# A two-layer graph network on one core: messages in four PSUM banks instead of two, and the rank chain cut into small pieces

## What was changed

`message_bank` and the waits get a ring of eight messages in banks 2 to 5 for chunks 0, 2 and 3; chunk 1 keeps four in banks 2 and 3. DVE's loops in chunks 0 and 2 are written out, since the bank of a tile no longer repeats from group to group. DVE's parts of the rank chain for chunks 2 and 3 are cut into pieces at steps 1, 2, 3, 5, 8, 12 to 17, 21 and 22 (the last two lie in group 6); PE's `step_tiles` goes from 15 to 18; the taking of places goes four steps later on PE (4, 10, 16) and on DVE (7, 13, 19), the last one two later. `keys` for chunk 2 goes from group 5 to group 8. All operations stay the same in kind, size and number.

```diff
-        def message_bank(u):
-            return bank[2 + u // 2 % 2][:, u % 2 * D:(u % 2 + 1) * D]
+        def message_bank(m, t):
+            pair = t // 2 + (T // 2 if m == NS - 1 else 0)
+            return bank[2 + pair % (2 if m == 1 else 4)][:, t % 2 * D:(t % 2 + 1) * D]
+
+        def message_ring(m, t):
+            return RING if m == 1 or m == 2 and t < RING else 2 * RING
...
             def rank_chain(s, u):
-                if u == 1:
-                    block_edges(s)
-                if u == 6:
-                    order_keys(s)
-                if u == 12:
-                    begin_blocks(s)
-                if u == 18:
-                    step_tiles(s)
+                if 1 <= u <= 3:
+                    block_edges(s, u - 1)
+                if u == 5:
+                    order_keys(s, 0)
+                if u == 8:
+                    order_keys(s, 1)
+                if 12 <= u <= 17:
+                    begin_blocks(s, u - 12)
+                if u == U + 1:
+                    step_tiles(s, 0)
+                if u == U + 2:
+                    step_tiles(s, 1)
...
             def place_side(s):
                 def side(i, u):
-                    if u in (3, 9, 15):
-                        take_places(s, i * 3 + (u // 6 - (TU + 1) * 3))
+                    if i == TU + 1:
+                        rank_chain(s, U + u)
+                    if u in (7, 13, 19):
+                        take_places(s, (i - TU - 1) * 3 + u // 6 - 1)
+                    if s == CH and i == TU + 3 and u == 1:
+                        keys(s)
                 return side
...
-                message_group(m, 0, first=True, sort=sort, side=side)
-                with dve.Fori(1, TU) as i:
-                    message_group(m, i, sort=sort, side=side)
+                for i in range(TU):
+                    message_group(m, i, first=i == 0, sort=sort, side=side)
                 message_group(m, TU, sort=sort, side=chain_side(m + 2) if rank else None)
                 side = place_side(m + 2) if rank else None
-                with dve.Fori(TU + 1, SI) as i:
+                for i in range(TU + 1, SI):
                     message_group(m, i, sort=sort, side=side)
...
-                if u % 2 == 0 and not (first and m == 0 and u < RING):
-                    pe.wait_ge(s_acc, i * U + (u + 3 - RING + m * T))
-                TE.matmul(message_bank(u), oh_m[:, u % OR, :], rows[:, u, :],
+                ring = message_ring(m, i * U + u)
+                if u % 2 == 0 and i * U + u + m * T >= ring:
+                    pe.wait_ge(s_acc, i * U + u + 3 - ring + m * T)
+                TE.matmul(message_bank(m, i * U + u), oh_m[:, u % OR, :], rows[:, u, :],
                           start=True, stop=True).then_inc(s_msg, 1)
...
-                    if u == 15:
+                    if u == 18:
                         step_tiles(s)
-                if TU < i < SI and u in (0, 6, 12):
+                if TU < i < SI and u in (4, 10, 16):
                     spread_places(s, (i - TU - 1) * 3 + u // 6)
-                if i == SI and u == 0:
+                if i == SI and u == 2:
                     spread_places(s, PAIRS - 1)
```

More of the change, by code:

```diff
@@ new lines, in block_edges @@
+            def block_edges(s, piece=None):
+                count_ahead(s, piece)
+                if piece in (None, 2):
+                    if s < CH:
+                        tile_counts()
+                    V.tensor_scalar(diag[:, :], ident_q[:, :], ahead[0:NB, CC - 1:CC], None,
+                                    ALU.mult).then_inc(s_diag, 1)
+            def rank_chain(s, u):
+                if 1 <= u <= 3:
[10 more added lines that the diff above has]
+                    step_tiles(s, 1)
@@ new lines, in order_keys @@
+            def order_keys(s, piece=None):
+                if piece in (None, 0):
+                    late = 2.0 ** 20 if s >= CH else 0.0
+                    iota_q = iota_q16[0:NB, 0:3, :].rearrange("p a q -> p (a q)")
+                    V.tensor_scalar(order_row[:, :], iota_q, float(NB - 1), late, ALU.is_equal, ALU.mult)
+                    step(V.tensor_scalar(order_col[:, :], part[0:NB, :], float(NB - 1), late, ALU.is_equal, ALU.mult))
+                    V.tensor_tensor(order_row[:, :], order_row[:, :], iota_q, ALU.add)
+                    step(V.tensor_tensor(order_col[:, :], order_col[:, :], part[0:NB, :], ALU.add))
+                if piece in (None, 1):
+                    dve.wait_ge(s_keyrow, s)
+                    V.scalar_tensor_tensor(key_row[:, :], RANK[0:NB, 208:208 + KP], 32.0, order_row[:, :], ALU.mult, ALU.add)
+                    step(V.scalar_tensor_tensor(key_col[:, :], ahead[0:NB, CC - 1:CC], 32.0, order_col[:, :],
+                                                ALU.mult, ALU.add))
+                    step(V.tensor_scalar(fewer[:, :], key_row[:, :], key_col[:, 0:1], None, ALU.is_gt))
+                    own = ahead[0:NB, CC - 1:CC] if s >= CH else col_f[0:NB, 0:1]
+                    V.tensor_scalar(lie_before[:, :], fewer[:, :], own, None, ALU.mult).then_inc(s_fewer, 1)
@@ new lines, in step_tiles @@
+            def step_tiles(s, piece=None):
+                k = s - CH
+                if piece in (None, 0):
+                    dve.wait_ge(s_tilerow, s + 1)
+                    V.tensor_scalar(tile_off[s % (NS - 1)][:, :], RANK[0:1, 0:T], -float(D), float((NB - 1) * D), ALU.mult, ALU.min)
+                    V.tensor_tensor(step_tile, iota_t16[0:1, :], RANK[0:1, T:2 * T], ALU.add)
+                    for h in range(2):
+                        n = steps_of(h)
+                        last = V.tensor_scalar(tile_col[0:n, h:h + 1], RANK[0:n, 2 * T + h:2 * T + h + 1], part[0:n, 0:1],
+                                               float(h * P), ALU.add, ALU.add)
+                    if s == NS - 1:
+                        V.tensor_scalar(done_row[:, :], RANK[0:1, 448:448 + NB], float(P), None, ALU.mult)
+                        V.tensor_scalar(done_off[:, :], RANK[0:1, 448:448 + NB], float(D), None, ALU.mult)
+                    step(last)
+                if piece in (None, 1):
+                    step(V.tensor_scalar(slot_off[k][:, :], step_tile, float(k * TG), None, ALU.add))
+                    for h in range(2):
+                        n = steps_of(h)
+                        V.tensor_scalar(at_tile[k][0:n, h, :], iota_t16[0:n, 0:TG], tile_col[0:n, h:h + 1], None, ALU.is_equal)
+                    step(V.tensor_scalar(slot_off[k][:, :], slot_off[k][:, :], RR - 1, D.bit_length() - 1,
+                                         ALU.bitwise_and, ALU.logical_shift_left))
+                    V.sem_inc(s_tileoff, 1)
@@ L924, in accumulate @@
                 dve.wait_ge(s_acc, t + (s * T + 1))
-                V.tensor_tensor(acc[:, ds(off, D)], acc[:, ds(off, D)], message_bank(u), ALU.add).then_inc(s_acc, 1)
+                V.tensor_tensor(acc[:, ds(off, D)], acc[:, ds(off, D)], message_bank(s, t), ALU.add).then_inc(s_acc, 1)
             def message_group(m, i, first=False, last=False, sort=False, side=None, summed=None, after=None):
@@ L977, in side @@
                     rank_chain(s, u)
-                    if s == CH and u == 3:
-                        keys(s)
                 return side
```

115 lines of the change are left out of this document (43 added, 72 removed).

## The computation

```python
edge_index = jnp.stack([src, dst])
h = jnp.maximum(_layernorm(x, axis=-1), 0.0)
# layer 0: support = h @ W0; out[dst] += support[src] * edge_weight; + bias
x = x + _L0_gnn_ref(h, src, dst, edge_weight, L0_gnn_weight, L0_gnn_bias)
h = jnp.maximum(_layernorm(x, axis=-1), 0.0)
# layer 1: xt = h @ W1[0..7]; out[src] += xt[edge_type, dst]; relu(out + bias)
x = x + _L1_gnn_ref(h, edge_index, edge_type_8, L1_gnn_weight, L1_gnn_bias)
```

## The kernel as it stood

| | us |
|---|---|
| median of 3 runs | 1305.94 (1303.9 to 1307.88) |
| the profiled execution | 1309.25, of it the span 1307.5 |
| first sum of chunk 0 / 1 / 2 / 3 | 174.6 / 473.9 / 809.2 / 1056.7 |
| last sum of chunk 3 | 1303.0 |

### One profiled run, no edit

The page is one execution under the profiler, slowest core; times in us unless marked ns, Lnnn a source line. Parts: engine busy times, 40 slices in busy tenths (PEclk is TensorE's granted clock), DMA queues, the critical chain, the costliest instruction groups (busy, mean ns, idle before and its releaser), DMA issues.

```text
span 1307.5 us, 24085 instructions
## 1 busy us (share of the span) xinstructions
PE 1022.4 (78%) x5311; PEld 732.6 (56%) x5311; DVE 990.9 (76%) x3416; ACT 752.1 (58%) x2039; POOL 908.0 (69%) x921
## 2 busy tenths in 40 slices
PE   5588867786887869998899997777777676776665
PEld 3578746665666647876677775444545432343333
DVE  7899899998888888876787765777777755555554
ACT  4999579995788548887588735767666300000000
POOL 1878577777777677777567623777777777777775
PEclk9999969997999979999999998999899979778887
DMA  4011233333333654666456664333333334444443
GB/s 146 2 31 39 45 101 101 101 99 100 97 97 100 89 158 145 190 198 181 129 182 184 169 132 137 104 104 106 104 105 105 105 112 119 117 117 117 117 121 90
DMA packets 83402, 150.29 MB, mean 115 GB/s; under 512 B 18262, under 2 KB 56628, under 8 KB 83300
## 3 DMA queue, kind: packets, MB, share of 16 engines
q0 software_dynamic: 42400, 109.49, 32.3%
q1 hardware_dynamic: 40900, 39.55, 9.0%
HBM read 115.90 MB, written 32.99 MB: 114 GB/s over the span
## 4 chain that ended last, share of the span: by engine, by line
PE 39%; DVE 19%; POOL 13%; issue 13%; DMA 9%; ACT 4%; DVEq 3%; ACTq 0%; POOLq 0%; SPq 0%
POOL rows L456 13%; PE bank L1304 12%; PE bank L1440 10%; DMA rows<-table,idx 8%; PE bank L1295 7%; PE bank L1323 7%; DVE x_sb L925 4%; DVE oh_t L860 3%; ACT oh_f L502 3%; DVE oh_m L910 2%; DVE oh_p L848 2%; DMA x_sb<-in_x_dram 1%; DVEq L917 1%; DVE oh_f L853 1%; DVE oh_m L913 1%
## 5 line engine op out<-in xcount | busy, mean ns | idle before, releaser
L440 POOL DMA_INDIRECT rows<-table,idx_ring x440 | 436.3, 992 | 172.4 <-issue 123.9
L456 POOL DMA_INDIRECT rows<-table,idx x392 | 373.9, 954 | 160.9 <-issue 143.8
L1323 PE MATMUL bank<-rows,oh_m 128*128 x880 | 333.0, 481 | 139.6 <-DMA rows<-table,idx 69.7
L925 DVE TENSOR_TENSOR x_sb<-x_sb,bank 128x256 f32 x880 | 364.4, 414 | 9.6 <-PE bank L1323 5.6
L1295 PE MATMUL bank<-oh_t,oh_f 125*128 125x220 bf16 x2425 | 352.1, 264 | 14.8 <-DVE oh_t L860 14.1
L1304 PE MATMUL bank<-rows,oh_m 128*128 128x256 f32 x880 | 287.2, 413 | 88.4 <-DVE x_sb L925 87.4
L502 ACT ACTIVATE oh_f<-oh_p,ew_part 125x128 bf16<-125x128 f16 x800 | 307.5, 681 | 32.2 <-DVE oh_p L848 29.5
L1295 PEld LDWEIGHTS bank<-oh_t,oh_f 125*128 125x128 f16 (+1 forms) x2425 | 263.9, 119 | 103.9 <-ACT oh_f L502 17.2
L502 ACT ACTIVATE oh_f<-oh_p,hi 125x128 f16<-125x128 f16 x400 | 269.9, 675 | 74.4 <-DVE oh_p L848 74.4
L1323 PEld LDWEIGHTS bank<-rows,oh_m 128*128 128x128 f32 x880 | 159.5, 219 | 264.9 <-issue 256.6
L860 DVE TENSOR_SCALAR oh_t<-iota_t,pos_t 125x220 bf16<-125x220 f16 x725 | 217.0, 312 | 77.7 <-PE bank L1323 38.7
(11 more groups left out here) (210 smaller groups left out, 715.5 us busy)
## 6 DMA issues: line engine op xcount, KB each, us to landing
table<-stage SPq DMA_DIRECT2D x100, 256.0 KB, 2.9
rows<-table,idx_ring POOLq DMA_INDIRECT x440, 2.9
rows<-table,idx POOLq DMA_INDIRECT x392, 2.7
table<-stage SPq DMA_DIRECT2D x25, 128.0 KB, 1.8
x_sb<-in_x_dram SPq DMA_DIRECT2D x1, 3072.0 KB
out_dram<-done_first SPq DMA_DIRECT2D x20, 128.0 KB
w_sb<-in_L_gnn_weight_dram SPq DMA_DIRECT2D x2, 1024.0 KB, 12.8
scattered<-pay,place POOLq DMA_INDIRECT x75
```

Source lines behind the costliest of these rows:

```text
L440: pool.indirect_dma_start(out=rows[:, u, :], out_offset=None, in_=table0[:, :], in_offset=bass.IndirectOffsetOnAxis(ap=idx_ring[:, u:u + 1 ...
L456: pool.indirect_dma_start(out=rows1[:, g % RR, :], out_offset=None, in_=table1[:, :], in_offset=bass.IndirectOffsetOnAxis(ap=idx[s % 2][:, ...
L925: V.tensor_tensor(acc[:, ds(off, D)], acc[:, ds(off, D)], message_bank(u), ALU.add).then_inc(s_acc, 1)
L1323: TE.matmul(message_bank(u), oh_m[:, u % OR, :], rows1_flat[:, ds(slot, D)], start=True, stop=True).then_inc(s_msg, 1)
```

## Timing with the edit

New time over old: 0.9901, so faster.

The kernel after takes 1294.11 us (median of 4 runs, 1292.7 to 1296.72), the kernel before 1306.01 beside it (4 runs): a ratio of 0.9901, with a 95% interval of 0.988 to 0.9922. The forecast was 1284, with 1277 to 1297 as its range. The direction and the range hold; of the 22 us forecast, 11.9 came.

The account below looks back on a forecast made before the run. POOL's gather issue was to bound chunk 0 (with DVE close) and layer 1, PE chunk 1. Terms -14.9 (chunk 0) and -7.1 (chunk 1) sum to -22.0, from 1305.94 to 1284 us; range 1277 to 1297.

Parts of the forecast that it names:

- Chunk 0's limit: Chunk 0: POOL's gather issue, 1.315 us each, becomes the limit once DVE's waits go; term -14.9 us.
- second rival: Chunk 0: DVE stays the limit and only the chain's stretch shrinks, -7.9 us; time 1291, chance 0.14.
- the forecast's own range: Whole kernel: 1279 to 1289 us, said to come from the bounds of the two terms.
- signs of being wrong: Chunk 0 at 1.36 a tile with DVE full or clock below 0.85; chunk 1 stalls over 2 us; chunks 2, 3 changed.
- I take off half, 1.0: End of chunk 0: gathers near layer 1's weight load land 2.0 us later; half, 1.0 us, is deducted from the gain.
- The 6.3 us: Start of chunk 1: estimated lag from the first gather's start to its sum, placing that sum at 457.9 us.
- Chunk 1: Chunk 1's rank chain: small pieces win 4.8 of 8.8 us of PE stalls, plus 2.3 of clock; term -7.1 us.
- these 2.3 as won: Chunk 1: 2.3 us lost to PE's lower clock after the two longest stalls, counted as gained.
- The first rival: Chunk 1: the pieces win nothing, leaving only chunk 0's term; time 1291, chance 0.16.
- Chunks 2 and 3: nothing: Layer 1: POOL's 1.259 us a gather sets the time, so the change gains and loses nothing there.
- the loops written out change no operation; I cost that at nothing: Chunk 0: writing out DVE's loops costs nothing, since chunk 1's written groups keep DVE no busier a tile.
- The fifth rival: Chunk 0: PE waits a little for each gather and its clock falls; slower, up to 1338, chance 0.05.

Follow-up runs that it names:

- the best version: Kernel after, plus weights loaded early in 16 pieces, empty places reading row p, w_lo subtractions split in 16, chunk 2's loops restored with four messages: 1285.94 us, ratio 0.9828.
- the spread rows: Kernel after, with places without an edge reading table row p on partition p instead of row 0 on all partitions: 1289.38 us, ratio 0.9869.
- both edits: Kernel after, with empty places reading row p on partition p and layer 1's weights loaded early in 16 pieces: 1290.02 us, ratio 0.9868.
- the early load: Kernel after, with layer 1's weights loaded in 16 pieces of 128 KB from chunk 0's message 20 on: 1288.0 us, ratio 0.9849.
- the chain alone: Kernel after with four messages everywhere (two banks), keeping the chain's pieces, moved keys and written loops: 1295.13 us, ratio 0.9906.

## Afterwards

### Why the prediction was right, and where its size was wrong

- **Chunk 0's limit** was named rightly. POOL's issue held: gather 220 starts at 448.0 against 451.6 forecast, 1.30 us each. DVE is not the limit of the whole chunk (second rival). It is full from tile 80 to 180, 52.81 of 56.70 and 72.66 of 73.65 us, and sets the pace there: at tile 120 the sum follows its gather by 10.6 us. But at tile 200 it is 5.3 again, so DVE has caught up with POOL, as the prediction had it, and key_row waits for nothing.
- **The number** lies in the range partly by luck. 1294 is above the 1279 to 1289 that I called the forecast's own range, and those two do not follow from the terms as written, whose bounds give 1278 to 1298. It lies under 1297 because I had made room for the first two rivals, and neither of them happened; that both name 1291, nearer to the result than 1284, is no evidence for them. Two of the signs of being wrong came up: a granted clock below 0.85 (0.69 in chunk 0's last group), and chunk 2 of another length.
- **The step that failed** is "I take off half, 1.0" for the weights. The sum follows its gather by 7.9 us in the best version (455.3 less 447.4; 6.3 in the prediction) and by 17.4 in after (465.4 less 448.0): the term is 9.5 us, not 1.0. So chunk 1's first sum came at 465.4 and not near 458, although POOL's start, 3.6 us ahead of the forecast, hid a part of it. The weights by themselves were sized nearly right; what the prediction lacks is the gathers of one row. By the same lag the weights beside gathers of different rows cost 1.5 us (9.3 with the spread rows, 7.8 with both edits), the one-row gathers without the weights 3.5 (11.3 with the early load), and the two together 9.6. I had read 4.9 us of landing, a median of three, as the weights' doing and as a small number. The same stretch had 0.68 of DMA's time beside 138 GB/s, against 0.35 at 97 just before, and by slices it began 12 us ahead of the weights, with one row read 128 times. And a landing of 4.9 us under a lead of 16 us tells what others had to wait for, not what it will take once each gather is awaited: here it was 14.6 us, and PE's clock fell on top.
- **The 6.3 us** from a gather to its sum count the gather's own 1.0 twice, since the landing is counted from the gather's start. Where nothing disturbed it, at tile 200 of after, it was 5.3 (428.3 less 423.0).
- **Chunk 1** came out a little better, -8.3 us from tile 60 on against -7.1: 9.1 won beside the chain (69.65 to 60.50), 0.7 in the 80 tiles behind it, 1.5 lost in the last group with the table's end. PE's stalls on sums that are left, by steps 1.3, 0, 1.5 (two) and 0.6 (two), where I had 1.4, 0, 1.9 and 0.7:

```profile
594.14 0.67 PE L1330 MATMUL bank<-rows,oh_m 128*128 128x256 f32 x2 [1.26 <-DVE x_sb L949]
...
614.45 0.67 PE L1330 MATMUL bank<-rows,oh_m 128*128 128x256 f32 x2 [0.45 <-DVE x_sb L949]
...
618.43 0.67 PE L1330 MATMUL bank<-rows,oh_m 128*128 128x256 f32 x2 [1.06 <-DVE x_sb L949]
...
626.21 0.67 PE L1330 MATMUL bank<-rows,oh_m 128*128 128x256 f32 x2 [0.33 <-DVE x_sb L949]
...
631.62 0.67 PE L1330 MATMUL bank<-rows,oh_m 128*128 128x256 f32 x2 [0.28 <-DVE x_sb L949]
```

  3.4 us, and every message behind a stall takes 0.67 at a granted clock of 1.00, as "these 2.3 as won" had it. The first rival falls.
- **"Chunks 2 and 3: nothing"** was 3.5 us off, and so was "the loops written out change no operation; I cost that at nothing". Chunk 0's first 80 tiles took 96.6 us with four messages and written loops against 100.05: 3.4 us won there, and as much lost in chunk 2. That POOL bounds layer 1 was right, but it is not untouchable for that: what DVE does as a gather begins is part of POOL's pace.
- **The fifth rival** (a falling clock): chunk 0 was granted 0.98 to 1.00 up to tile 200, with PE moving through four banks. The Trainium skill (TensorE: Matmul & The Clock Gate, A second HAM failure mode: psum-queue depth-cycling) reports such swings of the clock for a kernel that cycles through PSUM banks; no run here shows them to come from that. Two banks with the pieces (the chain alone) were granted 0.96 to 1.00 over the same stretches, so the 0.83 beside the chain in the earlier trace rows went with the chain's stalls and not with the number of banks. In the last 20 tiles of chunk 0 what this rival describes did happen: PE waited for gathers, stood idle for 3.93 us, and the granted clock there was 0.69.

### What to carry to other kernels

A change that lets an engine catch up with its supplier spends the supplier's lead, so list what that lead hides before counting the gain: look for stretches where DMA is busy at few bytes a second, even if nobody waits there yet. Two edits that are each worth nothing can be worth 10 us together at the place where they meet, and 8 in the time, so a limit that is "hidden anyway" should be tried with its cover removed. In padded work, let the padding read different rows.

### What the runs showed of the hardware

- Gathers that read one table row 128 times keep the 16 DMA engines busy 0.6 to 0.9 of the time at 53 to 107 GB/s, and land in 7.6 to 8.6 us (four landings, in the three versions with the early load and without spread rows); with a row for each partition, under the same issue, 0.2 to 0.4 and 2.6 to 2.9 us (four landings, three versions). Beside the first kind the two halves of a 2 MB load land in 7.3 and 24.7 us, beside the second in 5.4 and 8.7.
- A DVE operation with two SBUF inputs holds an indirect gather on POOL that begins under it: the gather takes 2.48 and 2.61 us beside 2.29, 1.25 beside 0.56, and at most 1.10 beside pieces of 0.41 in the two versions with eight messages (once 1.66 with four, where a piece and an oh_p ran back to back), against 0.95. One that starts well inside a gather costs it nothing (0.95 at 908.83 above, and in the median of 88 such gathers of after). The Trainium skill (SBUF — State Buffer, Who interferes with whom) names a pair of ports that the two engines share and infers that tensor_tensor leaves descriptor generation alone; these rows differ from that inference.
